# Products of ones on TensorE in four waits of the last stages

## The edit

A new stage `keep_busy(n)` issues n products of a 128x128 tile of ones with itself, in plain f32, into the first 128 columns of bank A0. Nothing reads them. It waits first for the ones to be set and for the last graph's `x1h`, which comes after layer 0's last use of A0. TensorE's drain gets it at four places, with n of 4, 6, 4 and 7. The `steps_of` helper is made to take a drain stage without a batch. No other engine's list changes.

```diff
     for stage, *norm, n in drain:
-        stage(*norm, Batch(B + n))
+        stage(*norm, *(() if n is None else batch(B + n)))
...
+            def keep_busy(n):
+
+                pe.wait_ge(s_memset, 1)
+                pe.wait_ge(s_x1h, B)
+                for _ in range(n):
+                    mm(A0[:, 0:P], ones[:, :], ones[:, :], True, True)
...
-                (l2_w_rows, -1), (l2_v, -1), (l3_y01, -2), (l3_p2, -2), (l3_tr, -1), (l3_p1, -2), (l3_y2, -1),
-                (l3_si_rows, -1), (l3_y01, -1), (l3_p2, -1), (l3_p1, -1),
+                (l2_w_rows, -1), (l2_v, -1), (l3_y01, -2), (l3_p2, -2), (keep_busy, 4, None),
+                (l3_tr, -1), (l3_p1, -2), (keep_busy, 6, None), (l3_y2, -1), (keep_busy, 4, None),
+                (l3_si_rows, -1), (l3_y01, -1), (l3_p2, -1), (keep_busy, 7, None), (l3_p1, -1),
```

## The computation

```python
# x: [32, 256, 256], adj: [32, 256, 256]
x = _layernorm(x + L0(x, adj, W))          # mean over neighbours, a linear map, relu
x = _layernorm(x + L1(x, adj, ...))        # hypergraph convolution, twice
x = _layernorm(x + L2(x, adj, ...))        # q * (adj @ k), softmax over nodes, times v
# L3
Xw = X @ Wv + bv
sj, si = Xw @ aw[:d, 0], Xw @ aw[d:, 0]
e = leaky_relu(sj[:, None, :] + si[:, :, None] + ab[0], 0.2)
alpha = A * exp(e)
T = alpha / (sum(alpha, -1) + 1e-12)
H = X @ Wk[0] + T @ X @ Wk[1] + T @ T @ X @ Wk[2] + biases
x = _layernorm(x + relu(H))
```

## Baseline

| what | value |
|---|---|
| median of 3 runs | 927.78 us (927.4 to 929.16) |
| the profiled execution | 930.54 us, its span 928.8 us |
| mean granted TensorE clock in it | 0.989 |
| TensorE busy | 893.5 us (96%) |
| VectorE, ScalarE, GpSimd busy | 768.2, 694.2, 577.4 us |
| chain that ended last | TensorE 91%, VectorE 5%, ScalarE 1% |

### Its profile

How to read it: one execution, slowest core, us unless ns; L and a number is a source line. 1 busy time by engine, 2 the same in 40 slices (tenths; PEclk the granted TensorE clock), 3 DMA queues, 4 the chain that set the end, 5 groups by cost and what they waited for, 6 DMA issues and landing times.

```text
span 928.8 us, 20825 instructions
## 1 busy us (share of the span) xinstructions
PE 893.5 (96%) x6628; PEld 846.9 (91%) x6628; DVE 768.2 (83%) x3219; ACT 694.2 (75%) x1606; POOL 577.4 (62%) x699
## 2 busy tenths in 40 slices
PE   5899999999999999999999999999999999999875
PEld 4789999999999999999999999999999999999764
DVE  4779888888988888898888889888888988888774
ACT  3577877777877778787777878777787777777642
POOL 2555666766666676666667666666766666665421
PEclk9999999999999999999999999999999999999997
DMA  7111011111101111110111111011111101100000
GB/s 275 35 36 35 12 36 47 47 47 47 47 12 36 46 48 47 47 47 13 36 46 48 46 47 46 13 36 46 47 47 47 44 15 36 35 25 12 12 12 23
DMA packets 20668, 38.92 MB, mean 42 GB/s; under 512 B 2640, under 2 KB 3152, under 8 KB 20560
## 3 DMA queue, kind: packets, MB, share of 16 engines
q1 hardware_dynamic: 20560, 37.60, 13.1%
HBM read 29.21 MB, written 8.39 MB: 40 GB/s over the span
## 4 chain that ended last, share of the span: by engine, by line
PE 91%; DVE 5%; ACT 1%; issue 1%; DMA 1%; POOL 1%; SPq 0%; POOLq 0%; ACTq 0%; DVEq 0%
PE bank L399 86%; PE bank L425 3%; PE bank L418 2%; DMA xt<-in_xt 1%; DVE norm_bn L942 1%; DVE t L1206 0%; DVE bank L1308 0%; DVE qv L1227 0%; DVE ul L961 0%; ACT x L692 0%; DVE y L1315 0%; DVE r1l L961 0%; DVE w3l L961 0%; DVE y L1299 0%; ACT bank L803 0%
## 5 line engine op out<-in xcount | busy, mean ns | idle before, releaser
L1432 POOL TENSOR_TENSOR norm_va<-norm_mv,eps_ln 128x2 f32<-128x2 f32 x96 | 32.9, 355 | 157.0 <-DVE norm_mv L949 156.9
L1439 POOL TENSOR_TENSOR norm_rstd<-norm_va,root 128x2 f32<-128x2 f32 x128 | 88.6, 700 | 3.4
L692 ACT ACTIVATE x<-t,norm_shift,norm_rstd 128x256 f32<-128x256 f32 x128 | 70.0, 594 | 20.0 <-DVE norm_shift L956 18.3
L961 DVE TENSOR_TENSOR zl<-bank,zh 128x256 fp32r<-128x256 f32 x64 | 27.1, 424 | 66.0 <-ACT t L692 65.6
L399 PE MATMUL bank<-w3h,x3th 128*128 128x258 f32 (+1 forms) x256 | 72.8, 367 | 2.5 <-DVE y L1315 2.2
L399 PE MATMUL bank<-w3l,x3th 128*128 128x258 f32 (+1 forms) x256 | 67.3, 344 | 0.0
L399 PE MATMUL bank<-w3h,x3tl 128*128 128x258 f32 (+1 forms) x256 | 67.2, 344 | 0.0
L692 ACT ACTIVATE x<-qv,norm_shift,norm_rstd 128x256 f32<-128x256 f32 x64 | 35.0, 595 | 41.0 <-DVE norm_shift L956 41.0
L1421 POOL TENSOR_TENSOR all<-al,alh 128x512 fp32r<-128x512 f32 x30 | 38.9, 1298 | 43.0 <-ACT alh L692 43.0
L803 ACT ACTIVATE bank<-bank,cols 128x256 f32<-128x256 f32 x128 | 51.6, 443 | 16.8 <-PE bank L399 16.8
L692 ACT ACTIVATE y<-bank 128x512 f32<-128x512 f32 x64 | 38.1, 598 | 30.2 <-PE bank L399 30.0
(11 more groups left out here) (209 smaller groups left out, 3585.7 us busy)
## 6 DMA issues: line engine op xcount, KB each, us to landing
xm<-in_xm SPq DMA_DIRECT2D x32, 257.0 KB, 2.7
at<-in_at SPq DMA_DIRECT2D x32, 256.0 KB, 3.0
xt<-in_xt SPq DMA_DIRECT2D x32, 256.0 KB, 4.0
out<-xo SPq DMA_DIRECT2D x32, 256.0 KB, 3.3
w_raw<-in_w SPq DMA_DIRECT2D x1, 768.0 KB, 6.9
x<-in_w_l SPq DMA_DIRECT2D x1, 512.0 KB, 3.4
w_raw<-in_w SPq DMA_DIRECT2D x1, 512.0 KB, 5.7
xo<-in_w SPq DMA_DIRECT2D x1, 512.0 KB, 5.8
```

The lines of the kernel that those rows point to most:

```text
L692: return nc.scalar.activation(out, src, ACT.Identity, **kw)
L961: return v.tensor_tensor(out, whole, f(high), ALU.subtract)
L1432: g.tensor_tensor(norms[n].va[:, :], norms[n].var, (eps_quarter if n == 1 else eps_ln)[:, :], ALU.add).then_inc(norms[n].s_va.sem, 1)
L1439: g.tensor_tensor(norms[n].rs[:, :], norms[n].var if n == HIDDEN else norms[n].va[:, :], root[:, :], ALU.pow).then_inc(norms[n].s_rs.sem, 1)
```

## Expected

The last 30 us were taken as bound by a chain between TensorE and other engines, TensorE at half clock for nearly half. Savings on l3_p1, l3_y2, l3_si_rows and l3_y01/l3_p2 summed to 3.4 to 3.9 us: 924.3 us, range 923.0 to 926.8.

## Measured

The edit hardly moved the run time (-0.25%).

The change took 925.73 us as the median of ten executions (923.79 to 928.07), the kernel before 927.72 us (926.81 to 929.16). The ratio is 0.9975 with a 95% interval of 0.9966 to 0.9984, so the change is faster by 1.5 to 3.2 us, 2.0 us by the medians.

A forecast was written before the change was run, and what follows sets the result against it.

The forecast's parts named there:

- the gain of 3.4: Whole kernel: 3.4 to 3.9 us less, predicted time 924.3 us; faster by over 0.2% given chance 0.83.
- its terms of 1.4, 1.4, 0.2 and 0.6 to 0.9 us: Savings if the clock holds: l3_p1 (-2) 1.4, l3_y2 1.4, l3_si_rows 0.2, stretch of l3_y01 and l3_p2 0.6 to 0.9 us.
- the fillers end before their waits do: TensorE's four drain waits: at full clock products take 0.95, 1.4, 0.95, 1.65 us in 1.19, 1.79, 1.28, 2.09 us, costing nothing.
- the slower ending: Products of ones run at half speed, overrun the first three waits by 0.6, 0.9, 0.6 us: 929.9 us; slower given 0.05.
- the clock would then hold: Drain: filling the 1.19 us wait at 898.5 leaves TensorE busier than the 2.09 us wait that did not lower the clock.
- The term for l3_p1 of the graph before the last: Drain chain, stage at 900.7 us taking 2.82 us at half clock: saves 1.4 us if the clock holds.
- The term for l3_y2: Drain chain, stage taking 2.93 us: saves 1.4 us if the clock holds.
- l3_si_rows: Drain stage: saves 0.2 us if the clock holds.
- l3_y01's half clock is mostly hidden: Stretch of 6.69 us with l3_p2: l3_y01 alone would save 2.3 us, but another chain limits it to 0.6 to 0.9.

## Afterwards

### Why the prediction came out as it did

The prediction was 924.3 us with a range of 923.0 to 926.8; 925.73 us was measured. The direction and the mechanism held; the gain of 3.4 was taken too large, as 2.0 us came out (1.5 to 3.2). The sum was also slightly off as written: its terms of 1.4, 1.4, 0.2 and 0.6 to 0.9 us make 3.6 to 3.9, not 3.4 to 3.9.

The main cause of the gain is that the products of ones (the fillers) keep TensorE's granted clock at 1.00 in the drain, where the kernel before spent 13.7 us of its profiled execution at 0.50. The stretch from the end of the second-last graph's l3_p2 to the end of the last l3_p1 shrank from 22.33 to 19.40 us. With eight more products of ones in TensorE's wait near 35 us in both kernels, so that the fall of the clock which often follows that wait could not blur the comparison, the fillers in the drain brought 927.01 us down to 924.48.

- That the fillers end before their waits do was right: 1.06, 1.50, 1.05 and 1.72 us were busy in waits of 1.19, 1.79, 1.28 and 2.09 us, and 0.30 to 0.53 us stayed idle in each. They cost nothing, and the slower ending (half clock and overrun, 929.9 us) did not occur.
- That the clock would then hold was right for all four fillers together. The reasoning, that the wait of 1.19 us before the last graph's transposes brings it down and that the wait of 2.09 us before the last l3_p1 does not, was read from one execution and failed. With the wait of 2.09 us left bare, the clock did fall behind it, at 915.9 us in a profiled execution with only the first filler and at 915.3 us in one with no filler in the drain. With the first filler alone the kernel took 927.18 us, no different from the kernel before, and with all but the first 927.08 us, 0.6 us under the kernel before beside it. The wait after which the clock falls differs between executions. Since the change fills all four, its forecast did not hang on which one it is. That each of the later three fillers is needed, no run shows.
- The term for l3_p1 of the graph before the last was mis-sized. I had it save 1.4 us; it saved 0.86 (2.82 to 1.96). Half of 2.82 takes the start-up of the products and the gap before the low half of z3 as if they scaled with the clock, and the stage's first 0.3 us (900.74 to 901) had been at full clock before as well. The same stage at full clock stood in the profile before, at 1.92 us, and should have been the measure.
- The term for l3_y2 was 1.4 us and measured 1.22 (2.93 to 1.71): it too does not halve. l3_si_rows gave 0.24 us for 0.2.
- That l3_y01's half clock is mostly hidden was right. Two waits appeared there at full clock, 0.94 us for VectorE's leaky relu and 0.32 us for ScalarE's copy, and the stretch of l3_y01 and l3_p2 gave 0.62 us, inside the 0.6 to 0.9 forecast. The four terms add up to 2.94 us.
- What I had not weighed is that the measure was one execution. The profiled one before took 930.54 us, 2.8 us over the median of its kernel, and it had two losses of clock: 0.989 as mean clock, where most executions had 0.991. One is near 37 us and has nothing to do with the change. It comes and goes: the ten executions of the change were at 923.8 to 924.4 us in four cases (clock 0.998) and at 925.6 to 926.2 in five (0.996). From the early fall's 3.4 us at half clock in 922 I estimate 0.002 off the mean clock, the step between these groups. With eight products of ones in that early wait too, the median fell to 924.5 us and eight of ten executions had 0.997 or 0.998. So about half of the change's executions seem to carry the early fall.

Of the 1.4 us between forecast and median, 0.5 is then the terms of the sum (3.4 against 2.94). The other 0.9 is not shown in full. With the early wait filled in both kernels the drain's fillers gave 2.5 us by the medians, less than the 2.94 of the profiled pair, so the profiled execution of the kernel before seems to have lost more in its drain than the typical one. And the early fall lowers the difference only if it is more frequent in the change than in the kernel before, which nothing here tells.

The Trainium skill, in "TensorE: Matmul & The Clock Gate", Part 1, says that the clock has two levels only, and that how many products run slow at a kernel's start differs between runs of one kernel, since the hardware's watch runs freely and does not start anew with the kernel. The traces agree on both: windows of 1 us without a change of level in them read 1.00 or 0.50, and of the same first twelve product records more ran slow in the profiled execution of the kernel before (5.49 us for all twelve) than in that of the change (4.63). That the falls in the drain move between executions for the same reason would fit, and is not shown.

What stays open besides is in how many executions of the kernel before the early fall happens. The clock's mean of 0.991 in most of them does not say whether one loss less was the early one or a part of the drain's; only profiled executions have windows.

### What to carry to other kernels

Where TensorE's waits in a serial tail (the last stages, each waiting for another engine) are filled with products that nobody reads, size each filler below its wait, put one in every wait of the tail rather than in the one that one trace blames, and price the gain by the same stage at full clock elsewhere in the trace, not by half of its time. Check the granted clock at the start of the kernel too: here one wait of 2.4 us in the fill was worth another 1.2 to 1.4 us by the medians (925.73 to 924.5 with the change, 928.39 to 927.01 without). For effects of 0.2%, compare many executions, by time and by mean clock, before believing one span. The mean clock counts idle time too: in the profiled execution of the change it was 0.998 although every product behind the start had 1.00, as the clock fell at 918 us, 4 us after the last product.

### What the runs showed of the hardware

Put in place of the products of ones, f32 transposes of the tile of ones held the granted clock at 1.00 through the drain as well as products did, and the drain took 19.4 us with either. The Trainium skill, in "TensorE: Matmul & The Clock Gate", Part 4 on PE-mode transpose, says that the full clock does not engage for transposes, which do not count as busy in the same way. The measurement decides here for holding a clock that is already full; whether transposes alone would bring it back from half, no run shows.

The clock is lost in different places with the same bare waits in the drain. With eight products of ones in the wait near 35 us and none in the drain, an execution was at half clock in 898 to 905 and again from 915.3 us; the kernel before was so from 901 to 914.7 us. The drain took 22.2 us (895.15 to 917.39) and 22.3 us (898.55 to 920.88), since l3_y01 at half clock costs only 0.6 us, while l3_p1 with most of it at half clock costs 0.8 to 0.9.

Products of ones, two records each of 128 columns, came out at 1.06 us for eight records and 1.72 us for fourteen. The difference, 0.66 us for six, is 0.11 us a record at full clock.

At the start of the span the granted clock of the windows and the pace of the products disagree. The windows up to 20 us read 1.00 in both kernels, yet two records of 512 columns took 1.05 us at 9 to 12 us in the kernel before, as they did at 0.50 in its drain (1.06 us at 911.7), against 0.63 us at full clock. So the mean clock leaves out this slow stretch, which was 0.9 us shorter in the profiled execution of the change.
